# Two group-norm conv layers: weights transposed on the host, taps summed by VectorE and GpSimd, a new order of jobs

### What is the reference?

```python
def gn(v, G=32, eps=1e-5):          # x is (4, 128, 192, 192): B, C, H, W
    g = v.reshape(B, H, W, G, C // G)   # the last axis of 192 is cut into 32 groups of 6 columns
    m = mean(g, axis=(1, 2, 4)); s = var(g, axis=(1, 2, 4))
    return (g - m) / sqrt(s + eps)

def layer(x, kernel_w, kernel_b):   # kernel_w (128*7, 128), rows in the order (o, k), k of 7 taps
    v = gn(x)
    kern = einsum('bchw,fc->bfhw', v, kernel_w) + kernel_b
    kern = kern.reshape(B, O, K, H, W)
    return x + einsum('bchw,bokhw->bohw', v, kern)

x = layer(x, w0, b0)
out = layer(x, w1, b1)
```

### What was edited?

The host hands over W as (c, o, k) for layer 0 and (c, k, o) for layer 1. The identity, the fourteen turning matmuls and the two ScalarE copies are gone. VectorE sums the taps of layer 0 with one reduction; GpSimd sums those of layer 1 with four additions, placed ahead of the last quarter-broadcast of job 0. The sum of W over channels for layer 0 now stands behind the first half-product. There are 11 batches of steps where there were 12, with a new ORDER and new places. VectorE squares only group 0, and ScalarE squares group 1 too. Of the layer-1 adds 9 are done by DMA, 1 by GpSimd, and 6 by VectorE (before: 10, 0 and 6). Fourteen VectorE adds stand behind one or more later multiplies instead of right after their own, and small steps can stand between.

```diff
-ORDER = "00010110000011010110100010111111"
-CHAIN_SIZES = (1, 2, 2, 3, 3, 3, 2, 5, 3, 3, 2, 3)
-ADD_BY_DMA = (0, 1, 2, 3, 4, 5, 7, 8, 9, 11)
-SQUARE0_ON_DVE = (0, 1)
+ORDER = "00010010010100110110001010111111"
+CHAIN_SIZES = (1, 2, 2, 2, 4, 3, 2, 5, 3, 5, 3)
+ADDED_BY = ("vvvvvvvvvvvvvvvv", "dddvddpdddvdvvvv")
+SQUARE0_ON_DVE = (0,)
...
-W_PE_PLACES = {("warm up", 0): -0.95, ("turn", 0): -0.8, ("rows", 0): -0.7, ("turn", 1): 1.1}
+W_PE_PLACES = {('warm up', 0): -0.99, ('rows', 0): 0.02}
...
-OTHER_DVE_PLACES = {("square", 0): -0.95, ("biases", 0): -0.7, ("square", 1): -0.65, ("rows", 0): -0.6, ("biases",
-    1): -0.5}
-
-ADD_PLACES = {0: 8.05, 1: 21.05, 2: 14.05, 3: 27.05, 4: 29.05, 5: 34.05, 7: 40.05, 8: 44.05, 9: 53.05, 11: 57.05}
+OTHER_DVE_PLACES = {('square', 0): -0.98, ('taps', 0): -0.96, ('biases', 0): -0.86, ('rows', 0): -0.84, ('biases',
+    1): 1.68}
+LATE_ADDS = {(0, 0): 1.02, (5, 0): 11.02, (7, 1): 16.02, (8, 0): 17.04, (10, 0): 21.06, (12, 0): 25.02, (19, 1):
+    40.02, (21, 1): 44.02, (26, 0): 53.02, (28, 0): 57.04, (29, 0): 59.02, (29, 1): 60.02, (30, 1): 62.02, (31, 0):
+    63.02}
+OTHER_POOL_PLACES = {('taps', 1): 3.02}
+RESIDUAL_PLACES = {3: 41.02, 9: 54.02, 6: 59.02, 14: 67.02, 15: 80.02, 18: 81.02, 17: 87.02, 22: 95.02, 24: 103.02,
+    27: 115.02}
...
-                    sp.dma_start(w_in[:, 0], w0.rearrange("(o k) c -> o (k c)", k=TAPS)).then_inc(w_loaded[0], 16)
+                    sp.dma_start(w_in[:, 0], w0).then_inc(w_loaded[0], 16)
...
-                nc.scalar.activation(wt[:, l], turned[l], ACT.Copy).then_inc(wt_ready, 1)
...
+            def add_residual(p, spreads):
...
+                if added_by(p) == "d":
+                    pool.dma_start(xs, y, accum_op=ALU.add).then_inc(residual_added[p], 16)
+                else:
+                    wait(pool, s_spread, spreads)
+                    nc.gpsimd.tensor_tensor(xs, xs, y, ALU.add).then_inc(residual_added[p], 1)
+                    pool.wait_ge(residual_added[p], 1)
+
+            def sum_taps(l, spreads):
+
+                pool.wait_ge(w_loaded[l], 16)
+                wait(pool, s_spread, spreads)
+                taps = w_in[:, l].rearrange("c (k o) -> c k o", k=TAPS)
+                nc.gpsimd.tensor_tensor(tap_sums[:], taps[:, 0:3], taps[:, 3:6], ALU.add).then_inc(taps_added, 1)
+                pool.wait_ge(taps_added, 1)
+                nc.gpsimd.tensor_tensor(tap_sums[:, 0], tap_sums[:, 0], tap_sums[:, 1], ALU.add).then_inc(taps_added, 1)
+                pool.wait_ge(taps_added, 2)
+                nc.gpsimd.tensor_tensor(tap_sums[:, 2], tap_sums[:, 2], taps[:, 6], ALU.add).then_inc(taps_added, 1)
+                pool.wait_ge(taps_added, 3)
+                nc.gpsimd.tensor_tensor(wt[:, l], tap_sums[:, 0], tap_sums[:, 2], ALU.add).then_inc(wt_ready[l], 1)
...
-            for h in range(-1, UNITS * len(jobs)):
+            for h in range(-1, ROWS * len(jobs)):
                 if h >= 0:
-                    spread(h // UNITS, h % UNITS)
+                    spread(h // ROWS, h % ROWS)
...
-            def turn_weights(l):
-                pe.wait_ge(w_loaded[l], 16)
-                if l == 0:
-                    pe.wait_ge(ident_ready, IDENT_STEPS)
...
-                for k in range(TAPS):
-                    mm = nc.tensor.matmul(turned[l], w_in[:, l, C * k:C * (k + 1)], ident[:], start=k == 0,
-                                          stop=k == TAPS - 1)
...
+            def sum_taps(l):
+
+                dve.wait_ge(w_loaded[l], 16)
+                nc.vector.tensor_reduce(wt[:, l], w_in[:, l].rearrange("c (o k) -> c o k", k=TAPS), AX.X,
+                                        ALU.add).then_inc(wt_ready[l], 1)
...
-            make_identity()
             other_work(-1)
             for p in range(len(jobs)):
                 for a in range(UNITS):
                     multiply(p, a)
-                    other_work(2 * (UNITS * p + a))
-                    if not by_dma(p):
-                        add(p, a)
-                    other_work(2 * (UNITS * p + a) + 1)
+                    other_work(UNITS * p + a)
...
+    for n, order in (("w0", (2, 0, 1)), ("w1", (2, 1, 0))):
+
+        shared[n] = np.asarray(shared[n]).reshape(C, TAPS, C).transpose(order).reshape(C, C * TAPS)
```

More of the change, by code:

```diff
@@ L52 @@
-W_PE_PLACES = {("warm up", 0): -0.95, ("turn", 0): -0.8, ("rows", 0): -0.7, ("turn", 1): 1.1}
-STEP_PLACES = ((-0.9, -0.85, -0.8, -0.75, -0.55, -0.45, -0.4, -0.35, -0.3),
[11 rows of a table removed]
-OTHER_DVE_PLACES = {("square", 0): -0.95, ("biases", 0): -0.7, ("square", 1): -0.65, ("rows", 0): -0.6, ("biases",
-    1): -0.5}
-ADD_PLACES = {0: 8.05, 1: 21.05, 2: 14.05, 3: 27.05, 4: 29.05, 5: 34.05, 7: 40.05, 8: 44.05, 9: 53.05, 11: 57.05}
-STORE_ORDER = (0, 2, 1, 3, 4, 5, 6, 7, 8, 9, 10, 12, 13, 11, 14)
+ORDER = "00010010010100110110001010111111"
@@ new lines @@
+CHAIN_SIZES = (1, 2, 2, 2, 4, 3, 2, 5, 3, 5, 3)
+ADDED_BY = ("vvvvvvvvvvvvvvvv", "dddvddpdddvdvvvv")
+SQUARE0_ON_DVE = (0,)
+ROWS_PLACES = (-0.98, 0.06, 0.1, 0.16, 1.02, 2.04, 2.12, 4.02, 4.1, 5.02, 6.04, 6.14, 7.02, 9.02, 10.08, 10.14,
+    12.02, 13.04, 13.1, 13.14, 14.04, 14.08, 18.08, 18.1, 20.1, 21.02, 22.02, 23.02, 23.06, 28.02, 28.04, 28.1)
+SQUARE_PLACES = (None, 0.04, 0.08, 0.12, 1.04, 2.06, 2.1, 4.06, 3.02, 6.02, 4.12, 10.02, 6.06, 6.1, 10.04, 11.02,
+    10.1, 13.02, 13.08, 14.06, 14.02, 18.04, 18.06, 15.04, 20.08, 20.04, 21.04, 22.04, 23.04, 25.02, 28.06, 28.08)
@@ new lines @@
+MEAN_SQUARE_PLACES = (-0.96, 0.14, 2.02, 4.04, 6.08, 10.06, 13.06, 15.02, 20.02, 23.08, 28.12)
+ROOT_PLACES = (0.02, 0.18, 2.08, 4.08, 6.12, 10.12, 13.12, 18.02, 20.06, 23.1, 28.14)
+S_PLACES = (-0.98, 1.02, 1.04, 2.04, 3.02, 3.04, 5.02, 6.02, 8.02, 9.02, 11.02, 12.04, 14.02, 15.02, 17.02, 18.02,
+    21.02, 22.04, 23.02, 24.02, 25.02, 26.02, 27.02, 34.02, 37.02, 40.02, 41.02, 42.02, 44.02, 48.02, 51.02, 53.02)
+STAT_PLACES = (-0.96, 2.02, 3.08, 7.02, 12.02, 17.04, 22.02, 27.04, 35.02, 45.02, 54.02)
@@ new lines @@
+W_PE_PLACES = {('warm up', 0): -0.99, ('rows', 0): 0.02}
+STEP_PLACES = ((-0.94, -0.92, -0.9, -0.88, -0.82, -0.8, -0.78, -0.76, -0.74),
[10 rows of a table added]
+OTHER_DVE_PLACES = {('square', 0): -0.98, ('taps', 0): -0.96, ('biases', 0): -0.86, ('rows', 0): -0.84, ('biases',
[3 more added lines that the diff above has]
+    63.02}
@@ L73 @@
+OTHER_POOL_PLACES = {('taps', 1): 3.02}
+RESIDUAL_PLACES = {3: 41.02, 9: 54.02, 6: 59.02, 14: 67.02, 15: 80.02, 18: 81.02, 17: 87.02, 22: 95.02, 24: 103.02,
+    27: 115.02}
+STORE_ORDER = (0, 3, 1, 2, 4, 5, 6, 7, 8, 9, 10, 12, 11, 13, 14)
 WARM_UP = (14,)
@@ L84 @@
 UNITS = 2
-IDENT_STEPS = 3 + C // QUADRANT
 STEPS = ("variance", "guarded variance", "inverse", "bias of s", "mean W 1", "second inverse", "correction", "std",
@@ L112, in __init__ @@
         self.first_of_1 = self.chain_of[1, 0]
-        act = dict(W_ACT_PLACES)
+        act = {}
         for p, job in enumerate(self.jobs):
@@ L125, in __init__ @@
         dve.update({("step", n, i): at for n, places in enumerate(STEP_PLACES) for i, at in enumerate(places)})
+        dve.update({("add", p, a): LATE_ADDS.get((p, a), UNITS * p + a + 0.5) for p, job in enumerate(self.jobs)
+                    for a in range(UNITS) if ADDED_BY[job[0]][job[1]] == "v"})
+        pool = dict(OTHER_POOL_PLACES)
+        pool.update({("residual", p): at for p, at in RESIDUAL_PLACES.items()})
         self.act = self.by_place(act, len(self.jobs))
         self.pe = self.by_place(pe, UNITS * len(self.jobs))
-        self.dve = self.by_place(dve, 2 * UNITS * len(self.jobs))
-        self.pool = self.by_place({("add", g): at for g, at in ADD_PLACES.items()}, UNITS * len(self.jobs))
-        self.turn_at = self.sums_after_turn()
+        self.dve = self.by_place(dve, UNITS * len(self.jobs))
+        self.pool = self.by_place(pool, C // QUADRANT * len(self.jobs))
+        self.y_users = [p for p, job in enumerate(self.jobs) if ADDED_BY[job[0]][job[1]] != "v"]
     @staticmethod
@@ L142, in by_place @@
         return work
-    def sums_after_turn(self):
-        order = [item for at in sorted(self.pe) for item in self.pe[at]]
-        return next(item[1] for item in order[order.index(("turn", 1)):] if item[0] == "sums")
     @staticmethod
@@ L169, in build @@
     jobs, slot, batches = plan.jobs, plan.slot, plan.batches
-    turn_at = plan.turn_at
     assert ROWS % UNITS == 0 and max(ROW, Z_COLS) <= 512 and ROW * ROWS == Z_COLS * Z_BANKS * UNITS == N
@@ L201, in build @@
         b_sum = sb("b_sum", [C, LAYERS])
+        tap_sums = sb("tap_sums", [C, 3, C])
         wt = sb("wt", [C, LAYERS, C])
@@ L205, in build @@
         averaging = sb("averaging", [C, C])
-        ident = sb("ident", [C, C])
-        along = sb("along", [C, QUADRANT])
-        across = sb("across", [C, QUADRANT])
         z_ps = ctx.enter_context(nc.psum_tensor("z_ps", [C, Z_RING, Z_BANKS, 512], F32))
@@ L211, in build @@
         stat_ps = ctx.enter_context(nc.psum_tensor("stat_ps", [C, 512], F32))
```

(109 more changed lines are left out.)

### What does the profiler show before the change?

How to read it: one execution, slowest core, us unless ns; L and a number is a source line. 1 busy time by engine, 2 the same in 40 slices (tenths; PEclk the granted TensorE clock), 3 DMA queues, 4 the chain that set the end, 5 groups by cost and what they waited for, 6 DMA issues and landing times.

```text
span 114.8 us, 2145 instructions; the slowest of 8 cores (113.1 to 114.8 us)
## 1 busy us (share of the span) xinstructions
PE 102.4 (89%) x582; PEld 61.1 (53%) x582; DVE 100.1 (87%) x247; ACT 74.4 (65%) x195; POOL 67.6 (59%) x144
## 2 busy tenths in 40 slices
PE   4974899999899999999999999999999999988800
PEld 3744485653555556455546753853754555744400
DVE  6051894996999999999999999999999999999991
ACT  4024449999899889798799897576298666430000
POOL 5005104805949999279196699597929859199000
PEclk9999999999999999999999999999999999999975
DMA  2989999999999499653059969596965065978794
GB/s 58 256 246 296 319 300 335 361 326 325 353 301 274 102 207 378 140 124 161 0 111 198 273 252 205 212 289 116 285 132 204 2 128 117 364 149 273 305 358 164
DMA packets 6555, 25.83 MB, mean 225 GB/s; under 512 B 784, under 2 KB 784, under 8 KB 6544
## 3 DMA queue, kind: packets, MB, share of 16 engines
q1 hardware_dynamic: 5040, 19.79, 49.1%
q0 software_dynamic: 1504, 5.91, 26.9%
HBM read 10.36 MB, written 9.44 MB: 172 GB/s over the span
## 4 chain that ended last, share of the span: by engine, by line
DVE 27%; issue 19%; POOL 18%; PE 15%; DMA 12%; ACT 4%; SPq 2%; POOLq 0%; DVEq 0%
POOL s_wide L384 16%; DVE z_ps L579 15%; DMA x_sb<-x 12%; PE z_ps L458 10%; DVE x_sb L587 5%; PE rows_ps L442 4%; DVE y_sb L579 4%; POOL x_sb L390 2%; ACT act_junk L334 2%; SPq L296 1%; ACT s_rows L354 1%; DVE beta L560 1%; SPq L298 1%; DVE var L529 1%; DVE stat_ps L552 0%
## 5 line engine op out<-in xcount | busy, mean ns | idle before, releaser
L384 POOL PARTITION_BROADCAST s_wide<-s_rows x128 | 59.4, 586 | 29.3 <-ACT s_rows L354 26.2
L458 PE MATMUL z_ps<-x_sb,wt 128*128 128x288 f32 x256 | 74.4, 425 | 2.5 <-DVE x_sb L587 1.7
L458 PEld LDWEIGHTS z_ps<-x_sb,wt 128*128 128x128 f32 x256 | 44.9, 190 | 29.3 <-DVE x_sb L587 11.9
L579 DVE SCALAR_TENSOR_TENSOR z_ps<-z_ps,beta,s_wide 128x576 f32<-128x576 f32 x44 | 36.0, 819 | 0.6
L334 ACT ACTIVATE act_junk<-x_sb 128x1152 bf16<-128x1152 f32 x30 | 34.6, 1154 | 2.1 <-DMA x_sb<-x 1.3
L587 DVE TENSOR_TENSOR x_sb<-z_ps,x_sb 128x576 f32<-128x576 f32 x44 | 33.3, 756 | 0.6
L442 PE MATMUL rows_ps<-x_sb,summing 128*32 128x288 f32 x256 | 22.2, 418 | 1.9 <-DMA x_sb<-x 1.8
L326 ACT ACTIVATE s_rows<-rows_ps 128x288 f32<-128x288 f32 x32 | 12.9, 402 | 12.0 <-PE rows_ps L442 11.3
L354 ACT ACTIVATE s_rows<-s_rows,s_bias,inv_var 128x288 f32<-128x288 f32 x32 | 18.3, 618 | 2.9 <-DVE s_bias L535 2.7
L579 DVE SCALAR_TENSOR_TENSOR y_sb<-z_ps,beta,s_wide 128x576 f32<-128x576 f32 x20 | 16.1, 814 | 1.0 <-DVE beta L560 0.7
L390 POOL DMA_DIRECT2D x_sb<-y_sb x10 | 8.9, 891 | 8.1 <-DVE y_sb L579 8.1
(11 more groups left out here) (37 smaller groups left out, 34.3 us busy)
## 6 DMA issues: line engine op xcount, KB each, us to landing
x_sb<-x SPq DMA_DIRECT2D x16, 576.0 KB, 17.7
out<-x_sb SPq DMA_DIRECT2D x15, 576.0 KB, 3.3
x_sb<-y_sb POOLq DMA_DIRECT2D x10, 576.0 KB, 5.2
w_in<-w SPq DMA_DIRECT2D x2, 448.0 KB, 9.5
out<-x_sb SPq DMA_DIRECT2D x2, 288.0 KB, 2.2
b_in<-b POOLq DMA_DIRECT2D x2, 3.5 KB, 8.4
```

The source lines that it names most:

```text
L384: nc.gpsimd.partition_broadcast(s_wide[:, p % S_RING, ROW * j:ROW * (j + 1)], s_rows[row, p % ROW_RING], channels=C).then_inc(s_spread, 1)
L458: mm = nc.tensor.matmul(z_of(p, a)[:, k], wt[:, layer], unit_of(x_sb[:, g], a)[:, k], start=True, stop=True)
L579: nc.vector.scalar_tensor_tensor(out=to, in0=z, scalar=beta[:, column:column + 1], in1=unit_of(s_wide[:, p % S_RING], a), op0=ALU.add, op1 ...
```

### What were the times without the change?

| | before |
|---|---|
| time, median of 3 runs (least to most) | 116.79 us (116.73 to 117.49) |
| span of the profiled execution, slowest core | 114.8 us (cores 113.1 to 114.8) |
| TensorE matmul busy | 102.4 us, 89% |
| VectorE busy | 100.1 us, 87% |
| ScalarE busy | 74.4 us, 65% |
| GpSimd busy | 67.6 us, 59% |
| DMA | 25.83 MB, mean 225 GB/s |

### What was expected?

The prediction took VectorE to bound the kernel once its first multiply has begun. Gains of 1.8 us at the start, 1.2 for steps and 1.2 for adds summed to 4.2 us, giving 112.6 us, range 110.6 to 115.4.

### What happened to the run time?

Change in run time: +27.5%.

The changed kernel took 149.19 us (median of 4 runs, 148.7 to 151.36) against 116.96 us for the kernel before, run beside it. The ratio is 1.2754, 95% interval 1.2685 to 1.2823. Only the run of 151.36 us was in the chip's slower state; the other three took 148.7 to 149.54 us. The forecast was 112.6 us.

The account below looks back on a forecast made before the run.

Parts of the forecast that it names:

- ScalarE's extra square and the GpSimd add: Added work on ScalarE and GpSimd, engines busy 65% and 59%; claimed to be off the path, with no cost counted.
- a small loss at the start: GpSimd's four tap additions wait for layer 1's W ahead of job 1's broadcasts; part lost, leaving a 1.8 us gain.
- The forecast's way to be slower: VectorE waits for beta or s_wide through new order and larger batches: 0.6 us in 11 chains, 6.6 us; chance 0.05.
- The other way: GpSimd's additions slow VectorE; shares the 6.6 us loss, about 119.2 us, and the 0.05 chance of being slower.
- VectorE as the one bound of the kernel: From its first multiply to the span's end but the last store, VectorE bounds; busy 19.85 of 20 us at 80-100.
- The gain at the start: First VectorE multiply expected near 11.5 us instead of 14.23; after a partial loss, 1.8 us kept.
- One chain less: Steps on VectorE: nine to eleven small operations of about 0.16 us saved, partly overlapped; 1.2 us.
- fourteen moved adds: VectorE adds no longer right behind their own multiply, 0.72 instead of 0.85 us start to start; 1.2 us counted.

### Why was the prediction wrong?

The main cause of the slowdown is what GpSimd does between two kinds of work: it has other code loaded, and stands still meanwhile. The change gave it ordinary additions (the taps of layer 1, one residual) in the midst of its broadcasts of the scale s. At each turn from broadcasts to additions or back the trace has an instruction MODIFY_POOL_CONFIG of 0.1 us or less, and behind it GpSimd stood still, for 11.5, 10.3, 6.8 and 6.6 us in the profiled run, 35.2 us in all. Since every multiply of VectorE needs a broadcast, VectorE waited 20.2 and 11.4 us. With both pieces of arithmetic taken off GpSimd and all else of the change kept, the kernel took 113.18 us instead of 149.19. With one addition of 0.39 us set among the broadcasts of the kernel before, that kernel took 129.14 us instead of 116.75; with a broadcast in its place, 117.35 us beside 116.53.

Point by point:

- "ScalarE's extra square and the GpSimd add fall on engines busy 65% and 59%, off the path." This is the step that failed, in its second half. The share of busy time says how much room an engine has for work of the kind that it does already; the turns between two kinds were not in the sum at all. The residual addition took 2.60 us, but with 6.8 us ahead of it and 6.6 us behind it. Kept alone, it made the kernel 16.5 us slower than without any GpSimd arithmetic (129.68 against 113.18). The extra square is in the 113.18 us kernel too, so it can't be what costs.
- The four tap additions were counted as a small loss at the start. They took 2.3 us; between the broadcasts around them lay 24.3 us. Kept alone, they cost 21.3 us (134.47 against 113.18). The additions alone would have been in time: W of layer 1 landed at 15.01 us, and from there they would have ended near 17.6 (an estimate, with the 2.57 us from their first start to their last end), while in the kernel without them the next broadcast came at 18.20 us.
- The price of a slower time was sought in the wrong place. The forecast's way to be slower, about 119.2 us, was that VectorE would wait for beta or for the broadcasts. It did wait for the broadcasts, 20.2 and 11.4 us, but not because of the order and the batches, to which the forecast put it down: they are kept in the 113.18 us kernel. The other way, GpSimd's additions slowing VectorE, didn't happen either: VectorE ran nothing while they ran.
- VectorE as the one bound of the kernel is not shown. Without GpSimd's arithmetic it is again busy nearly throughout (96.7 us of a span of 111.1). But TensorE's modelled busy time is then 20.00 us of 20 from 40 to 60 and from 60 to 80 us, where VectorE has 19.40 and 19.21, and there the chain that ended last goes over TensorE; it goes over VectorE from 82 us on.
- The time without GpSimd's arithmetic, 113.18 us, lies 0.6 us above the forecast. That is in part luck, since the terms below erred in opposite directions.
- The gain at the start was counted as 1.8 us and was 0.7. The first multiply did come earlier (12.26 us against 14.23 before). But the first multiply of the second job, which hangs on the load and the statistics of the next groups, came at 19.32 us against 20.02.
- One chain less and fourteen moved adds were counted as 1.2 + 1.2 = 2.4 us. From the first multiply of the second job to the end of the last add the kernel before took 112.32 - 20.02 = 92.3 us, the one without GpSimd arithmetic 108.30 - 19.32 = 89.0 us: 3.3 us less. The two weren't told apart. The end behind the last add is 0.3 us longer, and 0.7 + 3.3 - 0.3 is the 3.7 us between the spans 114.8 and 111.1.

Where the 35.7 us between the spans 146.8 and 111.1 arise, by the start of the same instruction of VectorE in the changed kernel and in the one without GpSimd arithmetic: 18.9 us at the first multiply of the second job (38.17 against 19.32), 1.0 more up to the last multiply ahead of the second hole (99.58 against 79.72), 11.5 more across it (111.83 against 80.44), and 4.3 from there to the end. In that last part the changed kernel's granted clock was 0.75 against 0.98, and GpSimd's broadcasts, which had lost their lead, stand on the chain of waits from 110.70 to 135.9 us. How the 4.3 us divide wasn't tried. That chain in the kernel after (start us, us, what):

```profile
110.70 3.63 POOL s_wide L372 x8
...
115.49 3.68 POOL s_wide L372 x8
...
125.04 3.24 POOL s_wide L372 x7
...
135.91 0.83 DVE z_ps L566
```

### What carries over to other kernels?

Before work is moved to GpSimd because it has time left, look at the kinds of work on it. One ordinary elementwise instruction among broadcasts cost two turns of 6 to 14 us each here, whatever its own length, and an engine whose output every job needs hands about all of it on. If such work must be on GpSimd, gather it ahead of the first broadcast or behind the last, where nobody waits for the turn. No run here tried that with additions; but the one exchange that the kernel before has, at 2.6 us, held up nothing that the waits show: its first broadcast waited for its input until 9.97 us. VectorE did the same tap sum in 1.08 us. In a trace the sign is an idle time that ends on nothing visible, ahead of the first instruction of another kind. The instruction that begins it is MODIFY_POOL_CONFIG: the timeline leaves it out, and it stands among the records of the source line of the next work.

### What did the runs show of the hardware?

- A turn between broadcasts and additions on GpSimd took 6.2 to 8.3 us in seven stretches on the slowest cores, and 10.1 to 12.4 us in five that ran beside the loads of x (DMA share 0.81 to 1.00). On the other cores of the same runs such stretches took 5.7 to 9.0 us away from the loads. Beside them a turn to additions took 10.6 to 14.2 us, and a turn back 7.9 to 9.6 us. Each began with a MODIFY_POOL_CONFIG of at most 0.33 us. The issue of a DMA by GpSimd needs no such turn (0.30 us ahead of it, right behind the addition).
- The GpSimd addition of 1152 columns took 2.60 us; VectorE's add of 576 columns has a mean of 0.75 us, so 1.5 us for as much (one of its two inputs is in PSUM, GpSimd's are both in SBUF). The Trainium skill, "GPSIMD Engine Reference", section 4.1 (Engine selection), calls elementwise work with two inputs about 2 times slower there; this trace has 1.7.
- TensorE's granted clock fell in the holes. In the first one it was 1.00 (2.4 GHz) from 22 to 23 us and 0.50 (1.2 GHz) from 24 us on; TensorE had been idle since 19.2 us. In the last 9.8 us of the hole it was 0.50. After those 9.8 us without work TensorE's first four products took 2.29 us, where four took 1.24 us or less in the kernel before; the two stretches of the kernel after below (start and end, length, busy time of TensorE, its weight loads, VectorE, ScalarE and GpSimd, granted clock, DMA share, GB/s) show 0.50 for the 3.2 us from the restart, and 0.90 in the next 3.0 us.

```profile
39.80:43.00 3.20, 3.16 (x12) 1.38 (x12) 3.20 (x12) 1.67 (x4) 0.93 (x3) 0.50 0.00 0
43.00:46.00 3.00, 3.00 (x20) 1.71 (x17) 2.63 (x8) 2.69 (x7) 1.58 (x4) 0.90 0.01 3
```
